# Another order of the instructions and another choice of banks for four graphs in one recurrent graph-network kernel

## The edit

Only the four lists change: the order of the steps on each engine and the PSUM banks of TensorE's steps. No step is added or taken away, and no function is touched. In the recurrence graph 2 now stands ahead of graph 1 (0, 2, 1, 3 in place of 0, 1, 2, 3), graph 0 is less far ahead, and graphs 1 and 3 are in their last steps together. On GpSimd `gate_sums` moves ahead of `var_eps0:3`, `rstd0:3` and `rstd1:0`; on TensorE `power1` moves from ahead of `adj:0.0` to behind `w5:2.0`. At the end the last layer goes through graphs 0, 2, 1, 3. The diff, cut to the head of two lists, the tail of TensorE's and all of GpSimd's (SCALAR, all of which is left out, changes in the same way):

```diff
...
 VECTOR = """
-    stats0:0 adj_lo adj_t_lo:0.0 adj_t_lo:0.1 norm0:0 stats0:1 h0_lo:0 power0_lo:0.1 power0_lo:0.0 norm0:1 stats0:2
...
+    stats0:0 adj_lo adj_t_lo:0.0 adj_t_lo:0.1 norm0:0 stats0:1 h0_lo:0 power0_lo:0.0 power0_lo:0.1 norm0:1 stats0:2
+    h0_lo:1 bias_lo stats0:3 norm0:2 x1:0 stats1:0 h0_lo:2 norm0:3 x1:1 norm1:0 gate_lo x1:2 ht_lo:0.0 h0_lo:3 stats1:1
...
 TENSOR = """
-    wake@0 turn_adj:0.0@4 turn_adj:0.1@6 power0:0.0@3 power0:0.1@4 power0_rest:0.1 power0_rest:0.0 turn0:0@6 hop0_a:0@7
-    hop0_a_low:0 hop0_b:0@1 turn0:1@3 hop0:1@5 hop0_low:1 out0:0@4 out0_hops:0 out0:1@6 out0_hops:1 turn0:2@3 hop0:2@0
-    hop0_low:2 turn0:3@5 out0:2@4 turn1:0@3 out0_hops:2 power1@2 adj:0.0@0 adj_low:0.0 hop0:3@6 u3:0.0@3 turn1:1@1
-    w4:0.0 w4_low:0.0 adj:1.0@0 adj_low:1.0 w5:0.0@5 w34:0.0 u5:0.0 hop0_low:3 u3:1.0@2 w4:1.0 w4_low:1.0 adj:2.0@5
...
-    adj:1.4@4 turn:2.4@5 var:0@6 adj_low:1.4 w34:3.2 u5:3.2 u3:1.4@2 w4:1.4 w4_low:1.4 row:0@3 adj:2.4@6 adj_low:2.4
-    w34:1.4 turn:3.3@0 w5:1.4@4 u5:1.4 u3:2.4@5 w4:2.4 w4_low:2.4 adj:3.3@7 adj_low:3.3 w5:2.4@1 back:1@3 w34:2.4 u5:2.4
-    u3:3.3@3 w4:3.3 w4_low:3.3 w5:3.3@4 back:2@2 w34:3.3 u5:3.3 turn2:1@7 attend_t0:0@5 attend_t1:0 column:1@0
-    turn:3.4@7 var:1@2 adj:3.4@4 adj_low:3.4 turn2:2@6 row:1@5 u3:3.4@2 w4:3.4 w4_low:3.4 w5:3.4@7 column:2@3 w34:3.4
-    u5:3.4 turn3:0@4 row:2@3 var:2@0 back_kept:3@7 back:3@2 hop3:0@0 hop3_low:0 attend_t0:1@1 out3:0@2 attend_t1:1
-    turn2:3@7 out3_hops:0 column:3@5 attend_t0:2@3 var:3@4 attend_t1:2 row:3@1 turn3:1@0 out3_c:0 hop3:1@0 hop3_low:1
-    out3:1@7 out3_hops:1 turn3:2@0 attend_t0:3@3 hop3:2@6 hop3_low:2 attend_t1:3 out3:2@0 out3_hops:2 out3_c:1 out3_c:2
-    turn3:3@5 hop3:3@3 hop3_low:3 out3:3.1@5 q3:3@1 q3_hops:3 out3:3.0@2 out3_hops:3 out3_c:3.1 out3_c:3.0
+    wake@0 turn_adj:0.0@7 turn_adj:0.1@5 power0:0.0@4 power0:0.1@3 power0_rest:0.0 power0_rest:0.1 hop0_a:0@1
+    hop0_a_low:0 hop0_b:0@0 turn0:1@5 turn0:0@6 hop0:1@4 out0:0@7 hop0_low:1 out0_hops:0 out0:1@1 turn0:2@0 hop0:2@3
+    hop0_low:2 out0_hops:1 out0:2@4 out0_hops:2 turn1:0@3 hop0:3@0 adj:0.0@7 adj_low:0.0 turn0:3@4 hop0_low:3 u3:0.0@1
+    w4:0.0 w4_low:0.0 out0:3@7 w5:0.0@0 turn1:2@5 w34:0.0 u5:0.0 adj:2.0@2 turn1:1@6 adj_low:2.0 out0_hops:3 turn:0.1@0
+    adj:1.0@5 u3:2.0@2 adj_low:1.0 adj:0.1@1 w4:2.0 adj_low:0.1 w4_low:2.0 w5:2.0@3 power1@0 u3:0.1@6 w34:2.0 w4:0.1
...
+    u3:3.3@4 w4:3.3 w4_low:3.3 turn2:0@2 adj:1.4@0 back:2@5 w34:3.3 adj_low:1.4 w5:3.3@2 column:0@5 u5:3.3 u3:1.4@0
+    var:0@1 w4:1.4 w4_low:1.4 row:0@7 turn2:2@1 w5:1.4@3 w34:1.4 turn:3.4@4 column:2@6 u5:1.4 adj:3.4@1 var:2@7
+    adj_low:3.4 u3:3.4@7 row:2@0 back:1@6 w4:3.4 w4_low:3.4 w5:3.4@6 attend_t0:0@5 attend_t1:0 w34:3.4 u5:3.4 turn2:1@5
+    back_kept:3@6 back:3@1 column:1@4 attend_t0:2@2 row:1@4 turn3:0@7 var:1@5 hop3:0@3 attend_t1:2 hop3_low:0 turn2:3@5
+    out3:0@7 column:3@6 out3_hops:0 row:3@2 var:3@1 turn3:2@5 out3_c:0 hop3:2@6 hop3_low:2 attend_t0:1@1 attend_t1:1
+    out3:2@2 out3_hops:2 attend_t0:3@5 attend_t1:3 out3_c:2 turn3:1@0 hop3:1@1 hop3_low:1 out3:1@3 out3_hops:1 turn3:3@0
+    hop3:3@2 hop3_low:3 q3:3@4 out3_c:1 q3_hops:3 out3:3.0@6 out3:3.1@7 out3_hops:3 out3_c:3.0 out3_c:3.1
 """
 POOL = """
-    var_eps0:0 rstd0:0 var_eps0:1 rstd0:1 pick cheb0 var_eps0:2 var_eps0:3 rstd0:2 rstd0:3 adj2_sum var_eps1:0 rstd1:0
-    gate_sums var_eps1:1 rstd1:1 state_lo:0.0 var_eps1:2 rstd1:2 state_lo:1.0 state_lo:0.1 state_lo:2.0 weights3
-    state_lo:1.1 state_lo:0.2 var_eps1:3 rstd1:3 state_lo:2.1 state_lo:3.0 state_lo:0.3 state_lo:1.2 state_lo:2.2
-    state_lo:0.4 state_lo:1.3 state_lo:3.1 state_lo:2.3 rstd2:0 norm2:0 state_lo:3.2 state_lo:1.4 state_lo:2.4 x2_half:0
-    rs:0 state_lo:3.3 x2_half:1 rstd2:1 norm2:1 x2_half:2 rstd2:2 norm2:2 state_lo:3.4 rs:1 rstd3:0 norm3:0 rs:2
-    x2_half:3 rstd2:3 rstd3:1 norm3:1 rs:3 rstd3:2 rstd3:3
+    pick var_eps0:0 rstd0:0 var_eps0:1 rstd0:1 cheb0 var_eps0:2 rstd0:2 gate_sums var_eps0:3 var_eps1:0 rstd0:3 rstd1:0
+    adj2_sum state_lo:0.0 var_eps1:2 rstd1:2 var_eps1:1 rstd1:1 state_lo:2.0 state_lo:1.0 state_lo:0.1 var_eps1:3
+    rstd1:3 state_lo:2.1 state_lo:3.0 state_lo:0.2 state_lo:1.1 weights3 state_lo:2.2 state_lo:3.1 state_lo:0.3
+    state_lo:1.2 state_lo:2.3 state_lo:3.2 state_lo:0.4 state_lo:1.3 state_lo:2.4 state_lo:3.3 x2_half:0 rstd2:0 norm2:0
+    state_lo:1.4 x2_half:2 rstd2:2 norm2:2 rs:0 state_lo:3.4 rs:2 x2_half:1 rstd2:1 norm2:1 rstd3:0 norm3:0 rstd2:3 rs:1
+    x2_half:3 rstd3:2 rs:3 rstd3:1 norm3:1 rstd3:3
```

More of the change, by code:

```diff
@@ new lines @@
+    h0_lo:1 bias_lo stats0:3 norm0:2 x1:0 stats1:0 h0_lo:2 norm0:3 x1:1 norm1:0 gate_lo x1:2 ht_lo:0.0 h0_lo:3 stats1:1
+    stats1:2 m_lo:0.0 norm1:2 rh:0.0 norm1:1 ht_lo:2.0 kept:0.0 lift:0.0 state:0.0 m_lo:2.0 ht_lo:1.0 x1:3 stats1:3
+    ht_lo:0.1 m_lo:0.1 rh:2.0 norm1:3 m_lo:1.0 kept:2.0 ht_lo:3.0 lift:2.0 state:2.0 rh:0.1 rh:1.0 ht_lo:2.1 kept:0.1
+    m_lo:2.1 lift:0.1 kept:1.0 state:0.1 lift:1.0 state:1.0 rh:2.1 m_lo:3.0 ht_lo:0.2 kept:2.1 ht_lo:1.1 rh:3.0 lift:2.1
+    state:2.1 m_lo:1.1 m_lo:0.2 ht_lo:2.2 kept:3.0 lift:3.0 rh:0.2 rh:1.1 state:3.0 m_lo:2.2 kept:0.2 lift:0.2 state:0.2
@@ new lines @@
+    ht_lo:3.1 kept:1.1 lift:1.1 rh:2.2 state:1.1 kept:2.2 ht_lo:0.3 m_lo:3.1 lift:2.2 ht_lo:1.2 state:2.2 m_lo:0.3
+    rh:3.1 kept:3.1 m_lo:1.2 ht_lo:2.3 rh:0.3 lift:3.1 m_lo:2.3 state:3.1 rh:1.2 kept:0.3 lift:0.3 state:0.3 ht_lo:3.2
+    rh:2.3 kept:1.2 lift:1.2 ht_lo:0.4 state:1.2 m_lo:3.2 lift:2.3 kept:2.3 ht_lo:1.3 m_lo:0.4 state:2.3 rh:3.2 kept:3.2
+    rh:0.4 m_lo:1.3 ht_lo:2.4 lift:3.2 state:3.2 kept:0.4 lift:0.4 state:0.4 rh:1.3 m_lo:2.4 x2:0 stats2:0 ht_lo:3.3
+    kept:1.3 var_eps2:0 rh:2.4 lift:1.3 state:1.3 m_lo:3.3 kept:2.4 lift:2.4 state:2.4 ht_lo:1.4 rh:3.3 x2:2 stats2:2
@@ new lines @@
+    var_eps2:2 m_lo:1.4 spread:0 kept:3.3 square:0 variance:0 lift:3.3 state:3.3 shift:0 rh:1.4 scores_t0:0 spread:2
+    ht_lo:3.4 square:2 scores_t1:0 kept:1.4 peak:0 variance:2 lift:1.4 nbias:0 state:1.4 shift:2 m_lo:3.4 inv_t0:0 x2:1
+    values_t0:0 inv_t1:0 stats2:1 values_t1:0 var_eps2:1 scores_t1:2 rh:3.4 scores_t0:2 peak:2 x3:0 nbias:2 stats3:0
+    kept:3.4 var_eps3:0 lift:3.4 inv_t0:2 x1_kept:3 values_t0:2 x2:3 spread:1 stats2:3 square:1 var_eps2:3 inv_t1:2
+    values_t1:2 h3_lo:0 variance:1 norm2_dve:3 shift:1 x3:2 stats3:2 var_eps3:2 scores_t0:1 spread:3 scores_t1:1
@@ L69 @@
+    square:3 norm3_dve:2 peak:1 nbias:1 variance:3 h3_lo:2 shift:3 inv_t0:1 values_t0:1 inv_t1:1 values_t1:1 scores_t0:3
+    scores_t1:3 peak_t0:3 nbias_t0:3 peak_t1:3 x3:1 nbias_t1:3 stats3:1 inv_t0:3 var_eps3:1 values_t0:3 inv_t1:3
+    values_t1:3 x3:3 h3_lo:1 stats3:3 var_eps3:3 result:2 norm3_dve:3 result:0 h3_lo:3 result:1 result:3.0 result:3.1
 """
 SCALAR = """
-    adj_hi adj_t_hi:0.0 adj_t_hi:0.1 h0_hi:0 power0_hi:0.1 power0_hi:0.0 h0_hi:1 h0_turned:0 hops0_b:0 bias_hi hops0_a:0
-    h0_turned:1 hops0:1 h0_hi:2 h0_turned:2 hops0:2 h1_hi:0 h0_turned:3 h0_hi:3 gate_hi state0:0 state_hi:0.0
@@ L73 @@
[L73 to L87, removed]
@@ L88 @@
-    leaky_t0:3 hops3:1 weights_t0:3 leaky_t1:3 h3_hi:2 weights_t1:3 h3_turned:2 hops3:2 tanh:3 q:1 q:2 h3_hi:3
-    h3_turned:3 hops3:3 q:3
+    adj_hi adj_t_hi:0.0 adj_t_hi:0.1 h0_hi:0 power0_hi:0.0 power0_hi:0.1 hops0_a:0 bias_hi h0_hi:1 hops0_b:0 h0_turned:0
+    h0_turned:1 h0_hi:2 h0_turned:2 hops0:1 hops0:2 gate_hi h0_hi:3 h1_hi:0 state0:0 state_hi:0.0 m_hi:0.0 h0_turned:3
+    hops0:3 r_gate:0.0 h1_hi:2 state0:2 z_gate:0.0 cand:0.0 h1_hi:1 state_hi:2.0 m_hi:2.0 state0:1 state_hi:0.1
+    state_hi:1.0 ht_hi:0.1 m_hi:0.1 r_gate:2.0 m_hi:1.0 z_gate:2.0 h1_hi:3 cand:2.0 r_gate:1.0 r_gate:0.1 warm state0:3
@@ new lines @@
+    ht_hi:2.1 state_hi:2.1 z_gate:0.1 state_hi:3.0 cand:0.1 m_hi:2.1 m_hi:3.0 z_gate:1.0 cand:1.0 r_gate:2.1
+    state_hi:0.2 ht_hi:0.2 ht_hi:1.1 z_gate:2.1 r_gate:3.0 cand:2.1 power1_copy:0 state_hi:1.1 m_hi:1.1 m_hi:0.2
+    z_gate:3.0 ht_hi:2.2 state_hi:2.2 cand:3.0 r_gate:0.2 r_gate:1.1 z_gate:0.2 m_hi:2.2 state_hi:3.1 cand:0.2 ht_hi:3.1
+    r_gate:2.2 cand:1.1 z_gate:1.1 ht_hi:0.3 z_gate:2.2 state_hi:0.3 m_hi:3.1 state_hi:1.2 cand:2.2 m_hi:0.3 ht_hi:1.2
+    r_gate:3.1 m_hi:1.2 state_hi:2.3 r_gate:0.3 z_gate:3.1 ht_hi:2.3 cand:3.1 m_hi:2.3 r_gate:1.2 z_gate:0.3 cand:0.3
@@ new lines @@
+    r_gate:2.3 ht_hi:3.2 z_gate:1.2 cand:1.2 z_gate:2.3 state_hi:3.2 ht_hi:0.4 state_hi:0.4 m_hi:3.2 cand:2.3 m_hi:0.4
+    ht_hi:1.3 state_hi:1.3 r_gate:3.2 state_hi:2.4 z_gate:3.2 r_gate:0.4 m_hi:1.3 ht_hi:2.4 cand:3.2 z_gate:0.4 cand:0.4
+    r_gate:1.3 m_hi:2.4 state_hi:3.3 ht_hi:3.3 z_gate:1.3 r_gate:2.4 cand:1.3 m_hi:3.3 minus_mean2:0 z_gate:2.4 cand:2.4
+    ht_hi:1.4 r_gate:3.3 state_hi:1.4 h2:0 z_gate:3.3 m_hi:1.4 minus_mean2:2 cand:3.3 r_gate:1.4 h2:2 raised_t0:0
+    state_hi:3.4 ht_hi:3.4 raised_t1:0 z_gate:1.4 cand:1.4 leaky_t1:0 leaky_t0:0 m_hi:3.4 weights_t0:0 weights_t1:0
@@ L90 @@
+    raised_t0:2 raised_t1:2 r_gate:3.4 minus_mean2:1 leaky_t1:2 tanh:0 leaky_t0:2 z_gate:3.4 cand:3.4 weights_t0:2 h2:1
```

(24 more changed lines are left out.)

## The program it belongs to

```python
# x: (32 graphs, 256 nodes, 128 features); adj: (256, 256), shared by all graphs
h = relu(layernorm(x)); x = x + relu(concat([h, A h, 2AAh - h, ...]) @ Theta1 + bias)   # layer 0
h = relu(layernorm(x))                                                                # layer 1: 5 recurrent steps
for _ in range(5):
    m = adj @ h                                        # m_in and m_out use the same adj
    u3 = h @ u3_w.T + u3_b
    z = sigmoid([m, m] @ w3_w.T + w3_b + u3)
    r = sigmoid([m, m] @ w4_w.T + w4_b + u3)
    hv = tanh([m, m] @ w5_w.T + w5_b + (r * h) @ u5_w.T + u5_b)
    h = (1 - z) * h + z * hv
x = x + h
h = relu(layernorm(x)); x = x + sigmoid(softmax(leaky(layernorm(scores) * adj + adj)) @ h)  # layer 2: attention
h = relu(layernorm(x)); x = x + sum of (h, A h, AA h, AAA h) @ weights                # layer 3
```

## Baseline

| what | value |
|---|---|
| time, median of 3 runs | 109.61 us (109.34 to 109.74) |
| profiled execution: its own time, its span | 109.27 us, 107.5 us |
| spans of the 8 cores | 106.9 to 107.5 us |
| TensorE busy | 101.8 us (95%) |
| VectorE, ScalarE, GpSimd busy | 82.9, 75.6, 46.9 us |
| shares of the chain that ended last | PE 70%, DVE 8%, DMA 6%, issue 5%, ACT 3%, POOL 3% |
| granted TensorE clock | 0.999 to 1.000 on all cores |

### Its profile

How to read it: one execution, slowest core, us unless ns; L and a number is a source line. 1 busy time by engine, 2 the same in 40 slices (tenths; PEclk the granted TensorE clock), 3 DMA queues, 4 the chain that set the end, 5 groups by cost and what they waited for, 6 DMA issues and landing times.

```text
span 107.5 us, 2449 instructions; the slowest of 8 cores (106.9 to 107.5 us)
## 1 busy us (share of the span) xinstructions
PE 101.8 (95%) x766; PEld 96.0 (89%) x766; DVE 82.9 (77%) x261; ACT 75.6 (70%) x213; POOL 46.9 (44%) x89
## 2 busy tenths in 40 slices
PE   7999899999999999999999999999979978999991
PEld 7997689999999999999999999997869867999990
DVE  0496497975789879797999898999987997894601
ACT  4445328788696896789777696899739997793420
POOL 4436999723818144105062543507867255220200
PEclk9999999999999999999999999999999999999999
DMA  2889200000000000000000000000000000001021
GB/s 67 179 214 318 113 0 6 0 0 0 3 9 3 0 0 0 6 0 0 0 0 6 0 3 0 0 0 0 3 6 0 0 0 3 0 6 49 19 79 49
DMA packets 2504, 3.07 MB, mean 29 GB/s; under 512 B 539, under 2 KB 1980, under 8 KB 2492
## 3 DMA queue, kind: packets, MB, share of 16 engines
q1 hardware_dynamic: 2204, 2.73, 9.1%
q10 hardware_dynamic: 288, 0.20, 0.7%
HBM read 2.40 MB, written 0.52 MB: 27 GB/s over the span
## 4 chain that ended last, share of the span: by engine, by line
PE 70%; DVE 8%; DMA 6%; issue 5%; ACT 3%; POOL 3%; SPq 2%; DVEq 0%; POOLq 0%; ACTq 0%
PE psum L814 10%; PE psum L832 7%; PE psum L833 7%; PE psum L837 7%; PE psum L994 7%; DMA theta_raw<-theta 6%; PE psum L807 6%; PE psum L827 6%; PE psum L821 5%; PE psum L1101 3%; PE psum L1047 3%; ACT scores L719 2%; PE psum L1085 2%; PE psum L1094 2%; POOL rstd L367 1%
## 5 line engine op out<-in xcount | busy, mean ns | idle before, releaser
L386 POOL TENSOR_TENSOR state_lo<-state,state_hi 128x256 fp32r<-128x256 f32 x20 | 15.3, 772 | 31.1 <-ACT state_hi L691 30.9
L832 PE MATMUL psum<-m_hi,gate_hi 128*128 128x256 f32 x60 | 18.7, 312 | 0.0
L367 POOL TENSOR_TENSOR rstd<-var_eps,minus_half 128x2 f32<-128x2 f32 x16 | 12.2, 763 | 10.8 <-DVE var_eps L448 10.3
L837 PE MATMUL psum<-m_lo,gate_hi 128*128 128x256 f32 x60 | 16.8, 286 | 0.0
L833 PE MATMUL psum<-m_hi,gate_lo 128*128 128x256 f32 x60 | 16.7, 280 | 0.0
L704 ACT ACTIVATE r_gate<-psum,gate_b 128x256 f32<-128x256 f32 x20 | 9.5, 477 | 6.4 <-PE psum L837 6.4
L994 PE MATMUL psum<-rh,gate_u 128*128 128x256 f32 x40 | 11.9, 378 | 0.0
L832 PEld LDWEIGHTS psum<-m_hi,gate_hi 128*128 128x128 f32 x60 | 11.4, 189 | 0.1
L833 PEld LDWEIGHTS psum<-m_hi,gate_lo 128*128 128x128 f32 x60 | 11.4, 189 | 0.1
L837 PEld LDWEIGHTS psum<-m_lo,gate_hi 128*128 128x128 f32 x60 | 11.1, 188 | 0.1
L814 PE MATMUL psum<-adj_tr_hi,ht_hi 128*128 128x256 f32 x40 | 11.0, 299 | 0.0
(11 more groups left out here) (156 smaller groups left out, 299.0 us busy)
## 6 DMA issues: line engine op xcount, KB each, us to landing
gate_raw<-gates SPq DMA_DIRECT2D x1, 512.0 KB, 7.3
weight_raw<-weight SPq DMA_DIRECT2D x1, 448.0 KB, 6.6
x<-x SPq DMA_DIRECT2D x3, 128.0 KB, 5.4
out<-x SPq DMA_DIRECT2D x3, 128.0 KB, 1.9
theta_raw<-theta SPq DMA_DIRECT2D x1, 320.0 KB, 6.9
adj_nat<-adj SPq DMA_DIRECT2D x2, 128.0 KB, 2.8
adj_tr<-adj_t SPq DMA_DIRECT2D x1, 256.0 KB, 6.0
x<-x ACTq DMA_DIRECT2D x1, 128.0 KB, 2.9
```

The lines of the kernel that those rows point to most:

```text
L367: pool.tensor_tensor(rstd[layer][g], var_eps[layer][g], minus_half[:], ALU.pow).then_inc(rstd_set[layer], 1)
L386: pool.tensor_tensor(state_lo[g], state[g], state_hi[g].bitcast(F32), ALU.subtract).then_inc(state_lo_set, 1)
L832: pe.matmul(out, gate_hi[:, which, :], v_hi, start=start, stop=False, skip_group_check=True)
L837: return pe.matmul(out, gate_hi[:, which, :], v_lo, start=False, stop=False, skip_group_check=True)
```

## Measured

The edit cost 0.52% of the run time.

The changed kernel took 110.27 us (median; 110.22 to 110.74), the kernel before 109.62 us beside it. The ratio is 1.0052, with a 95% interval of 1.0027 to 1.0077: slower by about half a per cent, where 109.3 us was forecast. Averaged over all eight cores and the timed executions the span went from 107.2 us (of the kernel before, timed beside the later runs) to 107.6 us, and that of the slowest core of each execution from 107.9 to 108.5 us, so it isn't a matter of one core alone.

The account below looks back on a forecast made before the run. TensorE was taken to bound the kernel where the change acts. A gain of 0.3 to 0.8 us at the end, less 0.2 us lost at the start, made about 0.3 us less: 109.3 us, range 108.1 to 110.5 us.

Parts of the forecast that it names:

- the cost at the start: Before the first recurrent step: gate sums ahead of graph 0's rstd delay it about 1 us, mostly covered; 0.2 us lost.
- The step on the recurrence: Recurrence: less TensorE work ahead and graph 1's last step as filler let graph 3 leave 0.5 to 1.0 us earlier.
- The step on the end: Attention and last layer: half the recurrence's gain is given back as attention 1 and 3 close up; 0.3 to 0.8 us remains.
- The filler: At the end: 0.9 us of graph 1's output moves behind graph 3's last transposes as filler.
- The forecast's 3.95 us: At the end: time claimed from the start of graph 3's attention matmuls to the start of its last transposes.
- The middle: Middle of the kernel: TensorE is full, 10.00 us busy in 10 us, so no reordering there can gain anything.
- The way to the other side: Strongest slower case: TensorE stands 0.7 us at graph 3's layer-0 product for the gate sums, tail gains nothing; 110.3 us.

## Review

### Why the prediction was wrong

The forecast was 109.3 us, 0.3 us less than before; the kernel got 0.65 us slower.

- **Main cause.** The loss is made ahead of the first recurrent step, by two limits that hide each other: the order of layer 0 on TensorE and ScalarE, and the weight sums of the gates put ahead of the statistics on GpSimd. With both put back in the changed kernel, and its recurrence and end kept, it took 109.64 us against 109.80 us of the kernel before beside it (ratio 0.9984). With one alone put back it took 110.27 us (layer-0 order, ratio 1.0048) and 110.03 us (gate sums and their consumers, 1.0030), against 110.27 us and 1.0052 of the changed kernel.
- **The step that failed: the cost at the start, put at 0.2 us.** It measured 0.8 us (mean of the cores, to the first recurrent matmul, the moved work taken out). The prediction looked at one part of it, the gate sums, and took it that layer-0 matmuls of other graphs would cover most of their delay. That held in the changed kernel as it stands: TensorE's wait at the first transposes of layer 1 is 0.17 us at most. But it passed over the other part, the order of layer 0. ScalarE's conversion of the bias rows now stands ahead of graph 1's first tile, TensorE's bias product stands one product earlier, and graph 0's transposes no longer stand ahead of its product with the squared adjacency. ScalarE was held by the transfer of the bias rows until 10.17 us on the slowest core and started graph 1's tile at 10.49 us, which had started at 8.89 us before. For this tile TensorE waits 0.39 us in the mean of the cores (1.39 us on one of them, none on four), for the low part of the squared adjacency 0.26 us; before it waited for neither. In the kernel before, this layer-0 order alone gave a ratio of 1.0037.
- **Why putting layer 0 back alone gained nothing.** TensorE then came to the first transposes of layer 1 too early for their input, which the gate sums had put off, and waited 0.60 to 0.64 us there on four cores.
- By the Trainium skill, page "PSUM — Partial Sum Buffer", section "Engine vs sequencer instructions", the queues of ScalarE, VectorE and GpSimd are strict FIFO. The trace agrees: a step whose input was ready stood 1.3 us behind the one that waited for the DMA (normalised tile done at 9.18 us, started at 10.49 us).
- **The step on the recurrence held.** Graph 3 was to leave it 0.5 to 1.0 us earlier; its last recurrent matmul starts at 82.29 us (mean of the cores) against 82.96 us, though the start had cost 0.8 us. TensorE is idle for 0.4 us between the first recurrent matmul and this one on the slowest core, where before it was idle for 0.9 us; the rest is work that now stands ahead of the first or behind the last of the two. That graph 1's last step fills graph 3's waits fits this, but wasn't tested by itself.
- **The step on the end held in sign, not in its size.** 0.3 to 0.8 us of net gain were forecast for recurrence and end; 0.2 us came. From graph 3's last recurrent matmul to TensorE's end it takes 1.25 us longer (22.99 against 21.74 us), with the same 1.1 us of idle time in it. Graph 1's attention transposes and score column, eight matmuls that moved behind it, take 0.96 us there from start to start; the forecast had put about 0.5 us. The remaining 0.3 us are wider spacing between matmuls.
- **The filler filled nothing.** Graph 1's output, which the forecast called filler, moved behind graph 3's last transposes. From them to TensorE's end it takes 4.82 us against 3.93 us, 0.9 us more for 0.9 us of work, because before there was no idle time there to fill. That output stands behind graph 3's last recurrent matmul in both kernels, so it is no part of the 1.25 us. The forecast's 3.95 us, said to run from graph 3's attention matmuls to its last transposes, ran in fact from the second half of them, at 97.17 us; the first half starts at 96.02 us.
- **The middle** was rightly left out: 10.00 us busy of 10 in both kernels.
- **The way to the other side** named in the forecast, 110.3 us through a wait in layer 0 and no gain at the end, gave the measured time by luck: TensorE stood at graph 1's product, behind the bias rows, not at graph 3's for the gate sums, where it did not wait, and recurrence and end did gain.

Open: the price of each move by itself. In the changed kernel the waits that show belong to the layer-0 order (0.65 of 0.76 us); the gate sums limit right behind them, so the two prices don't add up. The bias conversion alone, put back in the changed kernel (110.62 us) or moved ahead in the kernel before (109.92 us), gave times whose intervals overlap those of the kernels they came from.

### What to carry to other kernels

Where engines take fixed lists, read the head of a new schedule as closely as its body: everything there hangs on transfers whose landing differs from core to core, and an in-order queue turns one late input into a late engine. A wait that is removed may only uncover the next one at nearly the same time, so "putting it back changed nothing" doesn't acquit a suspect; put the suspects back together, each with its consumers. And count work that slides behind the last chain as time, unless that stretch shows idle time.

### What was not expected of the hardware

- The landing of one small transfer (33 KB, issued at 3.5 us) differs by core and execution: in the changed kernel's trace ScalarE began to convert it, straight from the wait, at 9.04 us on one core and at 10.17 us on another; with the layer-0 order of the changed kernel put into the kernel before, at 8.35 us on one and at 9.88 us on another.
- Two VectorE `TENSOR_SCALAR` of 128x128 took 0.60 us together, but 1.35 us where they met GpSimd's 1.28 us addition of 128x512, and 1.29 us beside its 128x384 one. The Trainium skill, page "SBUF — State Buffer", section "Who interferes with whom", has the two engines share a port pair: while VectorE is in a mode that takes two ports, which `tensor_scalar` can enter, the engine that issues first holds the pair for its whole instruction and the other is fully blocked. The durations beside the two large additions agree with that. Those beside GpSimd's `rstd`, 0.70 us on 128x2, do not: there the pair still took 0.60 us. Which mode VectorE was in, no run here shows. With layer 0 alone put back this lay on the way to the layer-1 transposes and accounts for 0.75 us of the norm's time; but the same norm took 1.29 us in the kernel before too, so it explains no difference between the kernels.
